# Bringing heads into the lanes of a delta-rule recurrence: selection products on TensorE in place of stores and fetches

### Which function is being tuned?

```python
h = patches(x) @ W + b + pos_embd; h = concat([h, txt], axis=1)   # 36 image + 32 text tokens, D = 256
# attention on _layernorm(h), 16 heads of 16 dimensions
qkv = (x @ Wqkv.T).reshape(B, T, 3, H, DH)
q = _l2norm(qkv[:, :, 0]); k = _l2norm(qkv[:, :, 1]); v = qkv[:, :, 2]
alpha = sigmoid(x @ Wg.T + bg); beta = sigmoid(x @ Wb.T + bb)
def step(S, inp):                                                  # S: B x H x 16 x 16, over the 68 tokens
    Sk = einsum('bhij,bhj->bhi', S, k_t)
    S = a * (S - b * Sk[..., :, None] * k_t[..., None, :]) + b * v_t[..., :, None] * k_t[..., None, :]
    return S, einsum('bhij,bhj->bhi', S, q_t)
h = h + outs @ Wout.T
# then a mixture of 8 experts (top 2) and a shared expert on _layernorm(h)
```

### Which lines change?

The weights of queries and keys are reordered on the host so that each block of 128 output features holds 8 dimensions of all 16 heads; a selection matrix `dims_of` (made once from the identity) then picks one dimension of every head, twice over for the two halves, into the 32 lanes of a batch element. The values' weights are reordered by row, and the projection writes lanes at once. ScalarE copies the lanes from PSUM to SBUF. The stores, the fetches and the padded buffers are gone, and the loads of the later weights are issued once the image keys are projected. The lists of TensorE, ScalarE and VectorE are put in another order.

```diff
+            def key_lanes(i, part):
+                a, b = LANE_STEPS[i][part]
+                if part:
+                    pe.wait_ge(act_qsq, TILES)
+                elif i == 0:
+                    pe.wait_ge(act_k, 1)
+                    pe.wait_ge(dve_const, 3)
+                else:
+                    pe.wait_ge(act_ksq, TILES)
+                dims_by_lane(bank[1 + i], k_s[i], a, b, pe_klanes)
...
+            def dims_by_lane(dst, of, a, b, done):
+                n = b - a
+                for j in range(DH):
+                    for batch in range(B):
+                        mm = pe.matmul(dst[batch * QUAD:(batch + 1) * QUAD, j * n:(j + 1) * n], dims_of[:, j % DIMS],
+                                       of[:, batch, j // DIMS, a:b], start=True, stop=True)
+                mm.then_inc(done, 1)
+
+            def value_lanes(i):
+                t = STEPS[i]
+                if i:
+                    pe.wait_ge(v_in, i)
+                for r in range(ROWS):
+                    first = 2 * D + r * QUAD
+                    by_lane(bank[3][:, r * t:(r + 1) * t],
+                            lambda b: [(wq[:, d, first:first + QUAD], xc[i][:, d, b * t:(b + 1) * t])
+                                       for d in range(KD)], pe_vlanes if r == ROWS - 1 else None)
...
             project(0, 1, 0)
             variances(0, 0)
             project(0, 1, 1)
-            for blk in range(KD):
-                project(0, 2, blk)
+            means(0, 1)
+            gates(0)
             lane_deviations(0)
             first_key_norms()
-            gates(0)
             key_products(0)
-            means(0, 1)
+            key_lanes(0, 0)
+            value_lanes(0)
+            variances(0, 1)
             for blk in range(KD):
                 project(0, 0, blk)
-            other_norms(0, 1)
-            variances(0, 1)
             for blk in range(KD):
                 project(1, 1, blk)
-            for blk in range(KD):
-                project(1, 2, blk)
+            other_norms(0, 1)
+            gates(1)
             lane_deviations(1)
-            gates(1)
-            other_norms(1, 0)
             for blk in range(KD):
                 project(1, 0, blk)
+            other_norms(1, 0)
+            value_lanes(1)
             other_norms(1, 1, pe_n2)
             key_products(1)
+            key_lanes(0, 1)
             query_products(0)
+            query_lanes(0, 0)
+            key_lanes(1, 0)
+            query_lanes(0, 1)
+            query_lanes(1, 0)
             query_products(1)
...
+LANE_SPLIT = GROUPS[0][1][1]
+LANE_STEPS = (((0, LANE_SPLIT * C), (LANE_SPLIT * C, STEPS[0])), ((0, STEPS[1]),))
...
+LANES_PLAN = (1, 2, 2, 0, 0, 0, 0, 0, 0)
...
             squares(0, 0)
             keys(0)
-            values(0)
             lane_deviations(0)
+            squares(0, 1)
             gates(0)
+            key_lanes(0, 0)
+            value_lanes(0)
             queries(0)
-            squares(0, 1)
             keys(1)
-            values(1)
             lane_deviations(1)
             gates(1)
             queries(1)
+            value_lanes(1)
+            lanes = [lambda: key_lanes(0, 1), lambda: query_lanes(0, 0), lambda: key_lanes(1, 0),
+                     lambda: query_lanes(0, 1), lambda: query_lanes(1, 0)]
             for c in range(CHUNKS[0]):
                 if c:
                     negated_values(0, c)
                     decay(0, c)
+                for _ in range(LANES_PLAN[c]):
+                    lanes.pop(0)()
...
-            store_keys(0)
-            store_values(0)
-            fetch_keys(k_lanes[0][:], k_d[0], k_stored[0], k_in[0])
-            fetch_values(0)
-            store_queries(0)
-            store_keys(1)
-            fetch_keys(q_lanes[0][:], q_d[0], q_stored[0], q_in[0])
-            store_values(1)
-            fetch_keys(k_lanes[1][:], k_d[1], k_stored[1], k_in[1])
-            fetch_values(1)
-            store_queries(1)
-            fetch_keys(q_lanes[1][:], q_d[1], q_stored[1], q_in[1])
-
+            sp.wait_ge(pe_k, 1)
             sp.dma_start(wo[:], w_out).then_inc(ld_out, 16)
...
+            keys_norms, other_norms = inverse_norms(0), inverse_norms(1)
+            centred(0, 1)
             guarded(0)
-            keys_norms, other_norms = inverse_norms(0), inverse_norms(1)
-            for part in (keys_norms[:5] + [lambda: gate_logits(0)] + keys_norms[5:] + [lambda: centred(0, 1)]
-                         + couplings(0) + [lambda: variance(0, 1)]):
+            for part in (keys_norms[:5] + [lambda: gate_logits(0)] + keys_norms[5:] + couplings(0) + [lambda: variance(0, 1)]):
```

More of the change, by code:

```diff
@@ L33 @@
 PARTS = tuple(-(-t // P) for t in TOK)
-LINE = 16
-PADDED = tuple(-(-s // LINE) * LINE for s in STEPS)
+DIMS = DH // KD
 SUB = tuple(t // n for t, n in zip(TOK, PARTS))
@@ L71 @@
 C_HEADS = C_POS + KD * PATCHES
-C_IDENT = C_HEADS + KD * QUAD
+C_IDENT = C_HEADS + QUAD
 C_IOTA = C_IDENT + P
@@ L96 @@
 POOL_SOLVES = ((0, 2), (1, 1))
+LANE_SPLIT = GROUPS[0][1][1]
+LANE_STEPS = (((0, LANE_SPLIT * C), (LANE_SPLIT * C, STEPS[0])), ((0, STEPS[1]),))
+LANE_PARTS = tuple(len(p) for p in LANE_STEPS)
 def group_no(i, grp):
@@ L127 @@
 FILL_FROM = 3
-POOL_CLEARED = 2 + 2 * TILES
+POOL_CLEARED = 1 + 2 * TILES
 POOL_WEIGHTS = 4
@@ L165, in fused_block @@
         ident = cst[:, C_IDENT:C_IDENT + P]
-        heads_of = cst[:, C_HEADS:C_IDENT].rearrange("p (k h) -> p k h", k=KD)
+        heads_of = cst[:, C_HEADS:C_IDENT]
+        dims_of = sb("dims_of", [P, DIMS, QUAD])
         h = per_tile("h", lambda i: [P, KD, TOK[i]])
@@ L176, in fused_block, with heads @@
         x2 = per_tile("x2", lambda i: [P, KD, TOK[i]])
[L178 to L185, removed]
+        heads_room = sb("heads_room", [P, (E + 1) * KD * TOK[0]])
+        def heads(n, i):
+            at = KD * (n * TOK[i] + (4 * TOK[0] if i else 0))
             return heads_room[:, at:at + KD * TOK[i]].rearrange("p (b k t) -> p b k t", b=B, k=KD)
[L188 to L191, removed]
+        q_s, k_s, q_sq, k_sq = ([heads(n, i) for i in range(TILES)] for n in range(4))
         kk_prod = per_tile("kk_prod", lambda i: [P, B, KD, CHUNKS[i], KK])
@@ L196, in fused_block @@
         gate_z, gate_t, gate = (per_tile(n, lambda i: [P, 2, STEPS[i]]) for n in ("gate_z", "gate_t", "gate"))
-        k_lanes, q_lanes = (per_tile(n, lambda i: [P, DH, PADDED[i]]) for n in ("kin", "qin"))
-        v_lanes = per_tile("vin", lambda i: [P, ROWS, PADDED[i]])
-        kin, qin, vin = ([tile[i][:, :, 0:STEPS[i]] for i in range(TILES)] for tile in (k_lanes, q_lanes, v_lanes))
+        kin, qin = (per_tile(n, lambda i: [P, DH, STEPS[i]]) for n in ("kin", "qin"))
+        vin = per_tile("vin", lambda i: [P, ROWS, STEPS[i]])
         n2, inv, newt = (sb(n, [P, NORMS]) for n in ("n2", "inv", "newt"))
@@ L248, in fused_block @@
         out_s = [sb("out_s0", [P, KD, TOK[0]]), sb("out_s1", [TOK[1], D])]
-        def dram(name, shape_of):
-            return [nc.dram_tensor(f"{name}{i}", shape_of(i), F32).ap() for i in range(TILES)]
-        q_d, k_d, v_d = (dram(n, lambda i: [B, H, DH, PADDED[i]]) for n in ("q_d", "k_d", "v_d"))
         comb_d = nc.dram_tensor("comb_d", [TOK[0], E + 1], F32).ap()
@@ L288, in fused_block @@
         ld_wpatch = [sem(f"ld_wpatch{n}") for n in range(PIECES)]
[L289 to L292, removed]
+        out_stored = [sem(f"out_stored{i}") for i in range(TILES)]
+        (pe_patch, pe_mean, pe_var, pe_rstd, pe_k, pe_q, pe_gate, pe_klanes, pe_vlanes, pe_qlanes, pe_n2, pe_kk, pe_qk, pe_lane_rstd, pe_sums, pe_turned, pe_wout,
          pe_router, pe_up, pe_down, pe_last_down, pe_h1) = (
-            sem(n) for n in ("pe_patch", "pe_mean", "pe_var", "pe_rstd", "pe_k", "pe_q", "pe_gate", "pe_v", "pe_n2",
+            sem(n) for n in ("pe_patch", "pe_mean", "pe_var", "pe_rstd", "pe_k", "pe_q", "pe_gate", "pe_klanes", "pe_vlanes",
+                             "pe_qlanes", "pe_n2",
                              "pe_kk", "pe_qk", "pe_lane_rstd", "pe_sums", "pe_turned", "pe_wout", "pe_router", "pe_up", "pe_down",
                              "pe_last_down", "pe_h1"))
-        (act_sq, act_rstd, act_k, act_q, act_v, act_ksq, act_qsq, act_lane_rstd, act_guard, act_tanh, act_gate, act_neg,
+        (act_sq, act_rstd, act_k, act_q, k_in, v_in, q_in, act_ksq, act_qsq, act_lane_rstd, act_guard, act_tanh, act_gate, act_neg,
          act_decay, act_sums, act_turned, act_t9, act_hs, act_h1) = (
-            sem(n) for n in ("act_sq", "act_rstd", "act_k", "act_q", "act_v", "act_ksq", "act_qsq", "act_lane_rstd",
+            sem(n) for n in ("act_sq", "act_rstd", "act_k", "act_q", "k_in", "v_in", "q_in", "act_ksq", "act_qsq", "act_lane_rstd",
                              "act_guard", "act_tanh", "act_gate", "act_neg", "act_decay", "act_sums", "act_turned", "act_t9",
@@ L320, in norm_no, with parts_for @@
             return phase * TILES + i
+        def parts_for(i, grp):
```

(75 more changed lines are left out.)

### What did one profiled run look like?

How to read it: one execution, slowest core, us unless ns; L and a number is a source line. 1 busy time by engine, 2 the same in 40 slices (tenths; PEclk the granted TensorE clock), 3 DMA queues, 4 the chain that set the end, 5 groups by cost and what they waited for, 6 DMA issues and landing times.

```text
span 133.0 us, 2544 instructions; the slowest of 8 cores (130.4 to 133.0 us)
## 1 busy us (share of the span) xinstructions
PE 93.8 (71%) x924; PEld 86.8 (65%) x924; DVE 96.6 (73%) x223; ACT 28.2 (21%) x84; POOL 68.6 (52%) x125
## 2 busy tenths in 40 slices
PE   6846996931200004995998887869969799999991
PEld 6745985921100004994997777768968699899980
DVE  0003047499999999999999997999999952374252
ACT  3000135341001202122221132353300011171200
POOL 3000203599867999779977998424396800100000
PEclk9997579997555555699999999999999999999999
DMA  3993034956169999300000000001500000100001
GB/s 88 222 274 124 0 73 102 227 129 161 31 165 323 313 341 396 128 0 2 0 0 5 0 0 2 0 0 16 190 0 5 0 0 5 39 5 0 0 0 39
DMA packets 10679, 11.32 MB, mean 85 GB/s; under 512 B 6956, under 2 KB 9132, under 8 KB 10412
## 3 DMA queue, kind: packets, MB, share of 16 engines
q1 hardware_dynamic: 9548, 9.79, 24.8%
q10 hardware_dynamic: 1120, 1.39, 3.7%
HBM read 9.91 MB, written 1.27 MB: 84 GB/s over the span
## 4 chain that ended last, share of the span: by engine, by line
POOL 31%; PE 25%; DVE 17%; issue 12%; DMA 10%; ACT 1%; SPq 1%; POOLq 0%; DVEq 0%
PE bank L445 19%; POOL read L1047 12%; DMA patch_room<-w_patch 6%; POOL read L1055 4%; PE bank L639 4%; POOL pool_room L344 3%; POOL X L351 3%; DMA wq_room<-comb_d 3%; DVE prod L1267 2%; DVE S L1289 2%; DVE W L1273 2%; POOL qdec L1018 1%; POOL heads_room L1064 1%; POOL rstd L944 1%; DMA comb_d<-comb 1%
## 5 line engine op out<-in xcount | busy, mean ns | idle before, releaser
L1047 POOL TENSOR_TENSOR read<-S,qdec 128x256 f32<-128x256 f32 x32 | 23.5, 745 | 10.0 <-DVE terms L1282 7.1
L445 PE MATMUL bank<-read,cst 128*128 128x128 f32 (+1 forms) x120 | 16.0, 299 | 17.9 <-POOL read L1055 17.9
L445 PEld LDWEIGHTS bank<-read,cst 128*128 128x128 f32 x120 | 15.6, 214 | 18.4 <-issue 16.7
L944 POOL TENSOR_TENSOR rstd<-vare,minus_half 72x2 f32<-72x2 f32 (+1 forms) x4 | 3.0, 742 | 23.1 <-DVE vare L1139 22.9
L687 PE MATMUL bank<-mean_w 128*128 128x128 f32 x100 | 14.0, 301 | 1.1 <-DVE mean_w L1112 1.1
L1267 DVE TENSOR_TENSOR prod<-S,X 128x512 f32<-128x512 f32 x16 | 14.0, 874 | 0.3
L687 PEld LDWEIGHTS bank<-mean_w 128*128 128x128 f32 x100 | 13.3, 215 | 1.2 <-DVE mean_w L1112 1.1
L1289 DVE TENSOR_REDUCE S<-terms 128x128 f32<-128x640 f32 x16 | 13.0, 812 | 0.2
L1282 DVE TENSOR_TENSOR terms<-W,kend 128x512 f32<-128x512 f32 x16 | 12.7, 795 | 0.1
L445 PE MATMUL bank<-x,wu 128*128 128x144 f32 (+1 forms) x80 | 10.7, 285 | 1.9 <-ACT heads_room L873 1.7
L837 ACT ACTIVATE terms<-S,gam 128x128 f32<-128x128 f32 x15 | 7.9, 526 | 19.1 <-DVE S L1289 19.1
(11 more groups left out here) (126 smaller groups left out, 165.9 us busy)
## 6 DMA issues: line engine op xcount, KB each, us to landing
wu<-w_up SPq DMA_DIRECT2D x1, 2048.0 KB, 12.5
wd<-w_down SPq DMA_DIRECT2D x1, 2048.0 KB, 17.7
wq_room<-comb_d SPq DMA_DIRECT2D x1, 648.0 KB, 3.9
patch_room<-w_patch ACTq DMA_DIRECT2D x2, 256.0 KB, 4.6
wsu<-w_shared_up SPq DMA_DIRECT2D x1, 512.0 KB, 12.4
patch_room<-patches SPq DMA_DIRECT2D x3, 144.0 KB, 4.6
kin<-k_d SPq DMA_DIRECT2D x1, 384.0 KB, 3.6
qin<-q_d SPq DMA_DIRECT2D x1, 384.0 KB, 3.8
```

The costliest lines, as they stand in the source:

```text
L445: mm = pe.matmul(dst, l, r, start=(n == 0), stop=(n == len(pairs) - 1))
L1047: pool.tensor_tensor(read[:, c, dims], S[:, g, :, dims].rearrange("p r j -> p j r").unsqueeze(3) .to_broadcast([P, half, ROWS, C]), qdec[i ...
```

### What were the times without the change?

| | us |
|---|---|
| median of 3 runs | 134.42 |
| the profiled execution's own time | 135.12 |
| its span on the slowest core | 133.0 |
| TensorE busy | 93.8 (71%) |
| VectorE busy | 96.6 (73%) |
| GpSimd busy | 68.6 (52%) |
| ScalarE busy | 28.2 (21%) |
| DMA queues, share of 16 engines | 28.8% |

### What was expected?

It took one chain through TensorE, VectorE and GpSimd, not transfer bandwidth, as the bound; removed waits, less work queued behind 3.2 us of lane products, left VectorE 0.6 to 0.8 us, giving 133.7 us, range 132.6 to 134.9.

### What happened to the run time?

The edit cost 9.5% of the run time.

The changed kernel takes 146.94 us (median of 10 runs, 146.60 to 148.91) against 134.35 us before: ratio 1.0946, 95% interval 1.0905 to 1.0988. It is 12.6 us slower. The medians in this text take in every run, the ratios leave out executions in which a die ran at a lower granted clock and longer, and where the two differ the ratio is the one to go by.

A forecast was written before the change was run, and what follows sets the result against it.

The forecast's parts named there:

- The waits for the fetched keys and values go: Near 24 us: VectorE's 0.83 us for keys, GpSimd's 0.97 for values, VectorE's 0.84 for GpSimd's result would be removed.
- 64 small products of lanes take 1.6 us, so TensorE has key lanes by 20.6 us and value lanes by 22.2: First image lanes on TensorE: 128 records per block, 1.8 us upper bound from 0.43 us per 30 records, 1.6 taken.
- Weight loads move from 35 to 17 us, under work that needs no transfer any more; nothing for them: Later weights' loads, issued earlier, were given no cost or gain, since the work above them needs no transfer.
- VectorE keeps 0.6 to 0.8 us by the text's gate logits: Text gate logits, at 26.93 us before, would start near 26.3, after queries and text keys give back part of the gain.
- 1.15 + 1.0: TensorE's projections behind the lane products: 1.15 us for queries, 1.0 for text keys (half of the 2.03 us row).
- The later lane products fall into TensorE's idle time: Lane products after the first ones would fit into TensorE's idle time up to 50 us.
- The way to the slower side, 135.3 us, by a lower clock or by ScalarE's order: Small products cost 1.9 us or more, or ScalarE delays keys and gates; gate logits at 27.9 us; slower overall: chance 0.18.

### Why was the prediction wrong?

The prediction was 133.7 us, with a range of 132.6 to 134.9; the kernel takes 146.94 us, and 134.35 before. The main cause of the 12.6 us: TensorE ran out of instructions. They come in packets of 16384 bytes, one to 128 matmul records and their weight loads, and the change puts 1932 matmul records where there were 924. Where a run of small products uses up such a page of instructions sooner than the next one is in, TensorE stands still. On the slowest core it did so for 3.5 and 5.4 us at the two page ends inside the first key and value lanes, and for 1.1 to 2.1 us at six later ones, with no semaphore behind it; each pause ended 1.1 to 1.6 us after an instruction packet was in. With 128 small products alone added to the kernel before it took 141.07 us, and with 13 large ones of the same engine time 134.20 us. The first pause stands behind 218 matmul records by the trace, on all eight cores, in that kernel with the small products and in the changed kernel alike. With the changed kernel's selection products halved and the weight loads put behind them the loss was gone (134.87 us, ratio 0.9962 with an interval of 0.9903 to 1.0020).

The page of the Trainium skill that bears on this is "Runtime: NRT & Kernel Launch", section "Instruction fetch mechanics": instructions are refilled in blocks of 16 KiB, 256 instructions each, by the sequencer's own DMA queue. The traces agree: 128 records, each a weight load and a matmul, from pause to pause (126 to 128 as the traces show them), and 15 instruction packets of 16384 bytes for 1932 records. The same section of the Trainium skill calls the crossing of a block mostly hidden and says that issue is slower than the refill. For small products the measurement decides otherwise: a block is used up in 1.9 us, and the next begins only 3.3 to 4.0 us after its own beginning.

Point by point:

- *The waits for the fetched keys and values go.* Right. No such wait is left, and with half the products and late weights the first elimination product started 3.6 us sooner than before, counted from the centred image tokens.
- *64 small products of lanes take 1.6 us, so TensorE has key lanes by 20.6 us and value lanes by 22.2.* This step failed. The pace was right while TensorE had instructions (72 records in 0.92 us), but the sum set block behind block at that pace. The value lanes were complete at about 31.8 us. What limits them is a page of 64 products in 3.3 to 4.0 us, and in 7.56 beside the weight loads, and not 1.6 us for 64 products; the pace was read from a row of 30 weight loads, too short to meet a page end.
- *Weight loads move from 35 to 17 us, under work that needs no transfer any more; nothing for them.* This step failed as well, and was worth 6.0 us: with the loads issued behind the lane products the kernel took 140.92 us in place of 146.94. The instructions are a transfer too. Beside the loads the packet at the second pause started 5.3 us after TensorE had gone on, not 1.0 to 1.6, and the page took 7.56 us.
- *VectorE keeps 0.6 to 0.8 us by the text's gate logits.* Wrong. They came at 37.41 us instead of 26.3. Part of this is the clock: behind its pauses TensorE ran at the lower level (0.50 from 25 to 35 us, where the kernel before had 1.00 and then 0.69), and the 16 projection records of the queries and text keys took 3.69 us, where the prediction had 1.15 + 1.0.
- *The later lane products fall into TensorE's idle time.* Wrong. The text values and five more blocks of key and query lanes, at a page's pace, lasted until 61 us, and ScalarE copies lanes ahead of what the recurrence needs, in fixed order. At 61.77 us VectorE waited 2.59 us for ScalarE. The fourth state update came 14.3 us later than before (63.52 against 49.23), where the first elimination had been 8.2 us late. With the loads late little but this part was left (first elimination 0.5 us late, fourth update 6.0): 140.92 us.
- *The way to the slower side, 135.3 us, by a lower clock or by ScalarE's order.* It named the low clock and ScalarE's order, and both had a part; the supply of instructions, which carries the loss, was not in it.

The rows of ScalarE and VectorE that show the last wait of the changed kernel:

```profile
60.92 0.60 ACT L824 ACTIVATE qin<-bank 128x512 f32<-128x512 f32 x1 [3.56 <-PE bank L511]
61.41 0.25 ACT L865 ACTIVATE prod<-X 128x32 f32<-128x32 f32 x1
...
61.77 0.72 DVE L1295 TENSOR_REDUCE W<-prod 128x32 f32<-128x544 f32 x1 [2.59 <-ACT prod L865]
```

A copy of query lanes that the recurrence did not need yet waited 3.56 us for TensorE, and the small copy behind it, that VectorE did need, waited with it.

How the 6.6 us that remain with late loads divide between page ends, clock and ScalarE's order was not separated by a run.

### What carries over to other kernels?

Count the instructions of a stretch, not only their durations: when many small products stand in a row on a critical path, price each page of instructions, 128 matmul records, at the 3.3 to 4.0 us of these traces (or at its busy time, if longer), and fold products together where a wider moving side gives the same result. Moving a bulk load earlier is not free merely because no other data are in transfer: here the instruction packets of the busy engine started 4 us later beside it, and the kernel took 6.0 us more. A gain at one engine is kept only if the next item in each fixed order comes earlier as well.

### What did the runs show of the hardware that was not expected?

- A product's column count (12, 24 or 32) did not change the time of a block of 128 records at the low clock: 1.93, 1.94 and 1.90 us.
- Page ends lie at fixed counts: in the changed kernel, with half the products, and with the extra small products in the kernel before, the first pause stood behind 218 records, and successive pauses 126 to 128 records apart (or twice that, where one page end passed without a pause), whatever the records were.
- The packet with the next instructions started only 1.0 to 1.7 us after TensorE went on behind a pause, took 0.9 to 1.5 us, and TensorE went on again 1.2 to 1.7 us after it was in. So in these stretches one page, and not more, was under way ahead of the one in use.
- Beside 5.2 MB of weight loads (DMA share 0.94 to 1.01) one page took 7.56 us on the slowest core and 6.2 to 7.8 on the others, instead of 3.3 to 4.0. The packet itself was not slower; it started later.
- The small products with their pauses cost a second time through the clock: the same 16 projection records took 3.56 us at a granted clock of 0.50 behind them and 2.03 us without. Whether the pauses or the small products bring the clock down no run separates; with half the selection products and late weight loads, where the pauses were 1.3 to 1.7 us, it fell as well (0.50 from 20 to 24 us).
